# Routing batches 6 and 7 one at a time instead of as a pair, and reordering the first and the ninth expert tile

**Trace summary.** One profiled execution on the slowest core, in us unless ns is written; L12 is line 12 of the kernel. 1 busy time (PEld: TensorE's weight loads), 2 busy tenths in 40 slices (PEclk: granted clock), 3 DMA queues, 4 the chain that ended last, 5 costly groups with the idle time before them and its releaser, 6 DMA issues.

```text
span 132.3 us, 3665 instructions
## 1 busy us (share of the span) xinstructions
PE 121.6 (92%) x1055; PEld 85.6 (65%) x1055; DVE 99.8 (75%) x281; ACT 90.1 (68%) x385; POOL 89.7 (68%) x161
## 2 busy tenths in 40 slices
PE   5979999899999999999999987999779999999960
PEld 5958644455665666576557765867558877887960
DVE  4966587988799998897999887678437674889542
ACT  0150989999689899989799646566438785776510
POOL 6989798999996569985792367578754765665000
PEclk9999999999999999999999999999999999999999
DMA  2657999899999900011111231111552321151242
GB/s 55 169 174 240 271 181 307 252 328 302 302 309 302 302 7 0 5 40 40 39 49 44 61 86 40 40 45 60 155 138 80 95 74 40 44 164 43 55 149 79
DMA packets 14269, 17.09 MB, mean 129 GB/s; under 512 B 2084, under 2 KB 12968, under 8 KB 14153
## 3 DMA queue, kind: packets, MB, share of 16 engines
q1 hardware_dynamic: 11321, 14.06, 35.4%
q0 software_dynamic: 1504, 2.24, 7.0%
q10 hardware_dynamic: 1424, 0.56, 1.6%
HBM read 13.31 MB, written 9.85 MB: 175 GB/s over the span
## 4 chain that ended last, share of the span: by engine, by line
PE 69%; DMA 9%; issue 7%; POOL 4%; DVE 4%; ACT 4%; SPq 2%; DVEq 0%; POOLq 0%
PE ps_s L1441 12%; PE ps_t L1457 12%; PE ps_t L1623 6%; PE ps_m L1475 6%; POOL y_lines L708 4%; PE ps_s L1437 4%; PE ps_s L1598 3%; PE ps_s L1602 3%; DMA x_nat<-in_x_dram 3%; PE ps_s L1599 3%; DMA w_nat<-y_lines 2%; DMA y_lines<-w_nat,x_tiles 2%; ACT probs L827 2%; PE ps_t L1614 1%; PE ps_s L1568 1%
## 5 line engine op out<-in xcount | busy, mean ns | idle before, releaser
L827 ACT ACTIVATE probs<-ps_s,neg_max 128x128 f32<-128x128 f32 x128 | 45.8, 424 | 3.1 <-DVE neg_max L952 3.0
L827 ACT ACTIVATION_READ_ACCUMULATOR probs<-ps_s,neg_max 128x1 f32 x128 | 33.4, 265 | 0.0
L708 POOL DMA_INDIRECT y_lines<-w_nat,x_tiles x21 | 20.6, 983 | 12.6 <-ACT w_nat L877 6.7
L952 DVE TENSOR_REDUCE neg_max<-ps_s 128x4 f32<-128x512 f32 x32 | 20.8, 683 | 4.8 <-PE ps_s L1441 4.5
L701 POOL DMA_INDIRECT sorted_du<-pay,place_i x16 | 15.7, 982 | 6.9 <-issue 3.5
L1441 PE MATMUL ps_s<-k_slot,qT 32*128 32x512 f32 x64 | 18.0, 640 | 0.0
L1623 PEld LDWEIGHTS ps_t<-w_sb,hiddenT 128*128 128x128 f32 x100 | 13.6, 190 | 6.5 <-issue 4.7
L1457 PE MATMUL ps_t<-ident,probs 128*128 128x128 f32 x128 | 17.7, 279 | 0.0
L1623 PE MATMUL ps_t<-w_sb,hiddenT 128*128 (+1 forms) x100 | 16.7, 289 | 0.8 <-ACT hiddenT L872 0.6
L960 DVE COPY probsT<-ps_t 128x512 f32<-128x512 f32 x26 | 16.6, 667 | 0.7 <-PE ps_t L1457 0.5
L865 ACT ACTIVATE cond_w_sb<-ps_s 128x256 f32<-128x256 f32 x25 | 9.6, 383 | 10.2 <-PE ps_s L1602 9.7
(11 more groups left out here) (289 smaller groups left out, 251.9 us busy)
## 6 DMA issues: line engine op xcount, KB each, us to landing
sorted_du<-blank_rows SPq DMA_DIRECT2D x1, 5850.0 KB, 21.7
w_nat<-in_L_ffn_W_dram SPq DMA_DIRECT2D x2, 1024.0 KB, 8.8
x_tiles<-sorted_du SPq DMA_DIRECT2D x25, 65.0 KB, 1.9
w_nat<-y_lines SPq DMA_DIRECT2D x4, 256.0 KB, 3.1
x_nat<-in_x_dram SPq DMA_DIRECT2D x2, 256.0 KB, 3.6
y_lines<-x_tiles SPq DMA_DIRECT2D x1, 512.0 KB, 7.1
cond_w_sb<-in_L_cond_W_dram SPq DMA_DIRECT2D x6, 64.0 KB, 2.4
out_dram<-x_nat SPq DMA_DIRECT2D x3, 128.0 KB, 1.9
```

What stands on the lines that cost most here:

```text
L708: pool.indirect_dma_start(out=y_lines, out_offset=bass.IndirectOffsetOnAxis(ap=x_tile(t)[:, D:D + 1].bitcast(I32), axis=0), in_=y_tile(t), ...
L827: last = nc.scalar.activation(probs[:, n % 3, i, :], ps_s[z][:, T * i:T * i + T], ACT.Exp, bias=neg_max[:, z, i:i + 1], accum_out=row_sum[ ...
L952: nc.vector.tensor_reduce(neg_max[:, n % 2, QC * i:QC * i + QC], s_bank(n, i).rearrange("i (c j) -> i c j", c=QC), AX, ALU.max, negate=True)\
```

**Timings so far.**

| | us |
|---|---|
| median of 3 runs | 134.37 (133.9 to 135.37) |
| profiled execution, its own time | 134.05 |
| its span | 132.3 |
| TensorE busy | 121.6 (92%) |
| VectorE busy | 99.8 (75%) |
| ScalarE busy | 90.1 (68%) |
| GpSimd busy | 89.7 (68%) |
| chain that ended last: TensorE's share | 69% |

**Computes.**

```python
x = x + attention(cond(x, category))
du = zX * lap_x(x) + zY * lap_y(x) + zR * x * (1 - x)
logits = du @ Wg                                   # 8 experts
top_vals, top_idx = top_k(logits, 2)
w = softmax(top_vals)
for e in range(8):
    h = silu(du @ W1[e]) * (du @ W2[e])
    out += (h @ W3[e]) * weight_of(e)
return x + out
```

**Modification.** The routing of the last pair (batches 6 and 7) is done as two units, 3 and 4, so that each helper now takes a unit instead of a pair. Small tiles (`duT`, `logits`, `top8`, `gap`, `place`) are addressed by the batch's slot. Unit 2 (batches 4, 5) is scored ahead of the last half of transposed probabilities, whose copy goes from VectorE to ScalarE, and its places come ahead of `norm_y(4)` on VectorE and of `weigh_values` of the last step on TensorE. Unit 3's transposition and score stand around the up products of tile 0 and its ranks on VectorE behind tile 0's gate; its places and unit 4's ranks follow ahead of `rest_of_x(2)`. Unit 4's positions stand on TensorE behind the up products of tile 2 and the down product of tile 0, and its places on VectorE between the silu and the gate of tile 1. At tile 8 the filler transposes and the wait on the sends go; its turn stands ahead of the down product of tile 6, and its up products behind that. The sums of the last two pairs are reordered, with the tiles brought back first for one and last for the other.

```diff
-        def choice_bank(p):
-
-            return ps_m if p == PAIRS - 1 else ps_u
+        def choice_bank(u):
+
+            return ps_m if u == 4 else ps_u
...
-        def duT_copied(p):
-            return (2, 4, 7, 9)[p]
-
-        def units_of(p):
-
-            return (1, 2, 3, 5)[p]
+        def duT_copied(u):
+            return (2, 4, 7, 9, 10)[u]
+
+        def pair_of(u):
+            return UNIT[u][0] // 2
+
+        def blocks(u):
+
+            return slice(TOPK * slots_of(u).start, TOPK * slots_of(u).stop)
...
             send_tokens(2)
             carry_gates(3)
             send_tokens(3)
+            carry_gates(4)
+            send_tokens(4)
 
             pool.wait_ge(zero_out, 16)
             for t in range(TILES - BACK):
...
             copy_probsT_half(STEPS - 1, 0)
             spread_inverses(B - 1)
             first_residual(3)
+            copy_probsT_half(STEPS - 1, 1)
             copy_invT(4)
+            tanh_gap(2)
             repeat_du(2)
-            tanh_gap(2)
             first_residual(4)
             last_reaction()
             round_x(0)
             round_x(1)
+            copy_duT(3)
             repeat_du(3)
             tanh_tile(0)
-            copy_duT(3)
+            copy_duT(4)
+            tanh_gap(3)
             round_x(2)
             for t in range(1, TILES + 2):
                 if t == 2:
-                    tanh_gap(3)
+                    tanh_gap(4)
+                if t == FIRST:
+                    round_x(SECOND)
                 if t < TILES and t != FIRST:
                     tanh_tile(t)
                 if t >= 2:
                     weigh_tile(t - 2)
+                if t == FIRST:
+                    tanh_tile(t)
+                    round_x(SECOND + 1)
                 if t - 1 < TILES:
                     copy_turned(t - 1)
                 if t == 1:
                     repeat_du(4)
-                if t == FIRST:
-                    round_x(SECOND)
-                    tanh_tile(t)
                 for g in range(3, GROUPS):
-                    if g != SECOND and t == turn_after(g):
+                    if g not in (SECOND, SECOND + 1) and t == turn_after(g):
                         round_x(g)
             store(act, 3)
 
...
-            def rank_experts(p):
-                dve.wait_ge(lg_mm, p + 1)
-                nc.vector.tensor_copy(logits[:, :, :], choice_bank(p)[:, 0:2 * E].rearrange("t (b e) -> t b e", b=2))
-                for b in range(2):
-                    last = nc.vector.max(top8[:, b, :], choice_bank(p)[:, E * b:E * b + E])
+            def rank_experts(u):
+                bank, n, here = choice_bank(u), UNIT[u][1], slots_of(u)
+                dve.wait_ge(lg_mm, u + 1)
+                nc.vector.tensor_copy(logits[:, here, :], bank[:, 0:E * n].rearrange("t (b e) -> t b e", e=E))
+                for i in range(n):
+                    last = nc.vector.max(top8[:, here.start + i, :], bank[:, E * i:E * i + E])
                 last.then_inc(top_done, 1)
...
-                    nc.vector.tensor_reduce(count[:, p // 2, :],
-                                            choice_bank(p)[0:1, 4 * E:12 * E].rearrange("a (m e) -> a e m", e=E),
+                dve.wait_ge(index_done, u + 1)
+                nc.vector.tensor_copy(top_f[:, here, :], top_i[:, here, 0:2]).then_inc(index_f, 1)
+                dve.wait_ge(index_f, u + 1)
+                nc.vector.tensor_tensor(chosen_b[:, pair_of(u), blocks(u), :], expert_f[:, 0:TOPK * n, :],
+                                        top_f[:, here, :].rearrange("t b (k a) -> t (b k) a", a=1)
+                                        .to_broadcast([T, TOPK * n, E]), ALU.is_equal).then_inc(chosen_done, 1)
+
+            def find_places(u):
+                bank, n = choice_bank(u), TOPK * UNIT[u][1]
+                dve.wait_ge(pos_mm, u + 1)
+                if u in (1, 4):
+                    nc.vector.tensor_reduce(count[:, u // 4, :],
+                                            bank[0:1, 4 * E:12 * E].rearrange("a (m e) -> a e m", e=E),
                                             AX, ALU.add).then_inc(count_cp, 1)
-                nc.vector.tensor_tensor(place[:, :, :], choice_bank(p)[:, 0:4 * E].rearrange("t (m e) -> t m e", e=E),
-                                        chosen_b[:, p, :, :], ALU.mult).then_inc(place_mul, 1)
-                dve.wait_ge(place_mul, p + 1)
-                nc.vector.tensor_reduce(place_f[:, :], place[:, :, :], AX, ALU.add).then_inc(place_sum, 1)
-                dve.wait_ge(place_sum, p + 1)
-                nc.vector.tensor_copy(place_i[:, p, :], place_f[:, :]).then_inc(placed, 1)
+                nc.vector.tensor_tensor(place[:, blocks(u), :], bank[:, 0:n * E].rearrange("t (m e) -> t m e", e=E),
+                                        chosen_b[:, pair_of(u), blocks(u), :], ALU.mult).then_inc(place_mul, 1)
+                dve.wait_ge(place_mul, u + 1)
+                nc.vector.tensor_reduce(place_f[:, blocks(u)], place[:, blocks(u), :], AX, ALU.add).then_inc(place_sum, 1)
+                dve.wait_ge(place_sum, u + 1)
+                nc.vector.tensor_copy(place_i[:, pair_of(u), blocks(u)], place_f[:, blocks(u)]).then_inc(placed, 1)
 
 
             def rate_tiles():
...
                 dve.wait_ge(part_done, p + 1)
                 nc.vector.tensor_tensor(line[:, b:b + 2, 0, :], partial[:, b:b + 2, :],
                                         line[:, b:b + 2, 1, :], ALU.add).then_inc(both_done, 1)
-
-            def add_last_tiles(p):
-                b = 2 * (p % 2)
-                dve.wait_ge(both_done, p - 1)
+                dve.wait_ge(both_done, 1)
                 dve.wait_ge(back_done, p - 1)
                 nc.vector.tensor_tensor(result[:, 2 * p:2 * p + 2, :], line[:, b:b + 2, 0, :],
                                         back_bank(p)[:, 0:2 * D].rearrange("t (b d) -> t b d", b=2), ALU.add)\
                     .then_inc(res_done, 1)
+
+            def add_lines_last(p):
+
+                b = 2 * (p % 2)
+                dve.wait_ge(back_done, p - 1)
+                nc.vector.tensor_tensor(partial[:, b:b + 2, :], x1[:, 2 * p:2 * p + 2, 1:D + 1],
+                                        back_bank(p)[:, 0:2 * D].rearrange("t (b d) -> t b d", b=2), ALU.add)\
+                    .then_inc(part_done, 1)
+                dve.wait_ge(line_in[p], 16)
+                dve.wait_ge(part_done, p + 1)
+                nc.vector.tensor_tensor(line[:, b:b + 2, 0, :], partial[:, b:b + 2, :],
+                                        line[:, b:b + 2, 0, :], ALU.add).then_inc(both_done, 1)
+                dve.wait_ge(both_done, 2)
+                nc.vector.tensor_tensor(result[:, 2 * p:2 * p + 2, :], line[:, b:b + 2, 0, :],
+                                        line[:, b:b + 2, 1, :], ALU.add).then_inc(res_done, 1)
 
             def add_lines(p):
...
             invert_sums(B - 1)
             count_first()
             what_first_leave()
-            copy_probsT_half(STEPS - 1, 1)
             rank_experts(2)
+            find_places(2)
             norm_y(4)
-            find_places(2)
             diffuse_along(3)
             diffuse(3)
             last_terms()
...
             silu(0)
             gate_hidden(0)
             rank_experts(3)
+            find_places(3)
+            rank_experts(4)
             rest_of_x(2)
             for t in range(1, TILES):
                 if t == FIRST:
                     rest_of_x(SECOND)
                 silu(t)
+                if t == FIRST:
+                    rest_of_x(SECOND + 1)
                 if t == 1:
-                    find_places(3)
+                    find_places(4)
                 gate_hidden(t)
                 if t == 3:
                     tabulate_second()
...
                 if t in (TILES - 4, TILES - 2):
                     add_lines((t - TILES + 4) // 2)
                 for g in range(3, GROUPS):
-                    if g != SECOND and t == turn_after(g):
+                    if g not in (SECOND, SECOND + 1) and t == turn_after(g):
                         rest_of_x(g)
-            add_both_lines(2)
-            add_both_lines(3)
-            add_last_tiles(2)
-            add_last_tiles(3)
+            add_lines_first(2)
+            add_lines_last(3)
 
         @block.tensor
         def _(pe):
...
-            def transpose_du(p):
-                pe.wait_ge(du_done, units_of(p))
-                for b in range(2):
-                    last = nc.tensor.transpose(choice_bank(p)[:, T * b:T * b + T], pay[:, 2 * p + b, 0, 0:D], ident[:, :])
+            def transpose_du(u):
+                pe.wait_ge(du_done, u + 1)
+                if u == 3:
+
+                    pe.wait_ge(place_mul, 3)
+                for i, b in enumerate(range(batches(u).start, batches(u).stop)):
+                    last = nc.tensor.transpose(choice_bank(u)[:, T * i:T * i + T], pay[:, b, 0, 0:D], ident[:, :])
                 last.then_inc(duT_mm, 1)
...
```

(133 more changed lines are left out.)

**After the run.** Slower: a run takes 3.3% more time than it did.

The change made the kernel slower: 138.34 us median (137.88 to 138.79) against 134.13, a ratio of 1.0326 with a 95% interval of 1.0282 to 1.037. The span of the profiled execution is 136.2 us (132.3 before).

A forecast was written before the change was run, and what follows sets the result against it. The prediction took TensorE to be paced by a dependency loop over four engines, tile by tile, with VectorE's routing between. Terms +3.0 - 1.85 - 0.2 gave about +0.9, so 135.2 us, range 133.4 to 136.8.

The forecast's parts named there:

- tile 1's gate 3.0 us later: VectorE's two routing rounds in series ahead of tile 1's gate: it starts about 3.0 us later, near 86.9.
- the passage from tile 7's up products to tile 10's: Fillers and a drained pipeline go at tile 8: an estimated 6.4 us instead of 8.25, a gain of 1.85.
- the end shorter by 0.2: Reordered sums at the kernel's end, where the last one starts at 129.49: they take some 0.2 us off.
- little to do for 3 us: TensorE, while tile 1's gate starts about 3.0 us later, was said to have little other work.
- The rounds of routing: Ranks, positions and places of batches 6 and 7, split and products ahead of tile 1's gate: 5.7 us, before 2.9.
- the last up product of tile 2 and the down product of tile 0: TensorE's products between the split and batch 7's positions, within the routing estimate: 0.7 us.
- The ranking also began: Start of the routing chain: batch 7's `du` was said to come some 0.3 us later.
- Tile 8's rows: Token rows: last send near 88.3, tile 7's up products near 94.3, so the rows are there in time.

**Why the prediction was wrong.**

The forecast was 135.2 us with a range to 136.8, from three terms: tile 1's gate 3.0 us later, the passage from tile 7's up products to tile 10's shorter by 1.85, the end shorter by 0.2. (Added up on the 134.37 us before, they give 135.3.) The measured time is 138.34.

**Main cause of the slowdown.** VectorE's in-order list puts batch 6's ranks and places and batch 7's ranks ahead of the split (the low part of the input) that the up products of tile 2 wait for, and batch 7's places ahead of tile 1's gate; that gate started at 87.99 us instead of 83.85, 4.14 us late. TensorE stood idle meanwhile, and its clock was then granted at half for about 7 us, which cost another 1.9 us. With this routing moved behind the gates of tiles 1 and 2, and the rest of the change kept, the gate started at 83.54, the clock stayed full and the time was 134.85 us, against 134.14 for the kernel before.

**The step that failed: a delay was counted as nothing but itself.** The forecast said that TensorE would have little to do for 3 us and went on to cost every later product at the durations of the busy kernel. In the changed kernel TensorE waited 1.34 us (83.8 to 85.1), its granted clock fell near 86.9, a second wait of 1.12 us followed (87.3 to 88.5), and the clock stayed at 0.50 until near 93.8. From tile 3's up products to tile 7's took 7.68 us (89.65 to 97.33) instead of 6.34. With 21 filler transposes in the two gaps and the chain left as it was, it took 6.24 (89.00 to 95.24) and the kernel 136.36 us: this term alone is 2.0 us by the medians, and with it absent the time would have been inside the range. The Trainium skill, "TensorE: Matmul & The Clock Gate", section "What's actually happening", says that "the default state is throttled, and activity releases the throttle", with 1.2 and 2.4 GHz as the two levels. The trace agrees: 0.50 and 1.00 are the levels that the windows settle at, and with the fillers as activity the level held.

**A term mis-sized.** The rounds of routing were estimated at 5.7 us from the first ranking to tile 1's gate and measured 6.52 (81.47 to 87.99). Rankings (1.0 each) and the split (0.4) came out as estimated; the last up product of tile 2 and the down product of tile 0 took 1.37 (85.13 to 86.50), not 0.7, with a gap between them. The ranking also began 0.5 us later than before, not 0.3. Together 4.14 us instead of 3.0.

**What held, and where luck had a part.** The passage from tile 7 to tile 10 was forecast at 6.4 us and took 6.38; with tile 8's old order put back it took 8.25 again and the kernel 139.80 us. Tile 8's rows were forecast to be there in time, with their last send at 88.3 and tile 7 at 94.3. No wait for them appears in the changed kernel, but both times were off: the send started at 89.66, and TensorE was later still, at tile 7 only at 97.33. In the three other kernels with the new passage (fillers in the gaps, the gate first, the routing moved) tile 7 came at 93.5 to 96.1, TensorE waited 0.6 to 0.9 us for the rows, and the passage took 6.7 to 6.9 us. That the rows did not bind was thus luck. From tile 10's up products to the end of the span took 32.5 us, against 32.8 before, about the 0.2 forecast; whether the reordered sums are the reason was not tried by itself.

**The sum as measured,** in profile times: +4.14 at tile 1's gate, +0.56 from there to tile 3 (1.66 against 1.10) and +1.34 from tile 3 to tile 7, both lengthened by the half clock, which lasted to about 93.8, -1.87 in the passage, -0.27 to the end: +3.9, the difference of the spans (136.2 - 132.3). Against the forecast of +0.95, the gate is 1.14 over and the half clock 1.90, which was counted as nothing; the other two terms are within 0.1.

**What to carry to other kernels.**

When a reorder lets TensorE stand idle, allow, beside the delay, for what the matmuls behind it cost should the clock fall to half, taken from rows at that level; here this second term was nearly half of the loss of 4.2 us. In an engine's in-order list, put what the bottleneck waits for (the split, the gate) ahead of work that has slack (ranks and places, which only feed sends needed several tiles later). The slack is not endless: with the routing moved behind the gates, TensorE waited 0.6 us for a later split and 0.9 us for rows. A gain in one passage and a loss ahead of it are best told apart by undoing one at a time, since the total shows only their sum.

**What the runs showed of the hardware that was not expected.**

In each kernel whose clock fell, one wait of 1.34 or 1.35 us had begun before the fall, with only short gaps close to it. With tile 1's gate put ahead of batch 7's places the clock fell inside that wait (1.00 in 84.0 to 84.5 us, 0.55 in 84.5 to 85.0), and the product right after it took 0.79 us. In the changed kernel the same wait was there, the same product took 0.50, and the clock fell some 2 us later, near 86.9, still ahead of the second long wait. The same wait was thus followed by the fall at different times; what sets the moment was not tried.

Shorter waits went by without a fall. The kernel before had one of 0.91 us, ahead of the positions of batches 6 and 7; with the routing moved there was one of 1.01 us (78.0 to 79.0), and two of 0.55 and 0.50 us within 88 to 90, where TensorE was busy 0.94 us. No window of either from 70 to 100 us granted less than 1.00. Whether the length of a wait or its place decides was not tried.

Filler transposes whose results nobody reads held the clock: with 12 of them in the first gap and 9 in the second it stayed at 1.00 in every window from 84 to 94 us. Whether one of the two groups would do was not tried.
